# Edge blocks one stage deeper with rings of five, and the layernorm transposes one step ahead of their readers

## What was changed

The blocks' rings of gathered rows and of one-hot matrices have five slots instead of four, and GpSimd gathers block k+1 at item "edge k" where it gathered block k. The second item of a block ("edge_exp", ScalarE alone) becomes "edge_half", in which VectorE also weights the rows and builds the one-hot matrices, as it did in "edge" before. Node and row numbers are copied out of the records ("records"), so that the records' room can be used again; three blocks are gathered ahead of "edge 0" instead of four. In the order, "edges" and "rows" come later, `h1_t` comes before the last "up" of the next group, `h2_t` before the last tile's "down", and "context" after two tiles of "down" instead of ahead of them.

```diff
     def feed_forward_up(l, s):
-        put(1.05 * tiles(s) / GT, "h2_t", l, s)
         for f in range(FB):
+            if f == FB - 1 and s >= 1 and l < LAST:
+                put(1.05 * tiles(s - 1) / GT, "h1_t", l + 1, s - 1)
             put(1.7 * tiles(s) / GT, "up", l, s, f)
...
     def keys(l, s):
-        put(1.05 * tiles(s) / GT, "h1_t", l, s)
         put(3.5 * tiles(s) / GT, "keys", l, s)
...
         if s >= 1:
+            turn("h1_t", 0, s - 1)
             keys(0, s - 1)
...
                 put(0.0, "ln2", l, s)
-                if l < LAST:
+            for i in range(tiles(s - 1)):
+                if i == 2 and 2 <= s < NGR and l < LAST:
                     context(l + 1, s - 2)
-            for i in range(tiles(s - 1)):
+                if i == tiles(s - 1) - 1 and s < NGR:
+                    turn("h2_t", l, s)
                 feed_forward_down(l, s - 1, i)
...
-    edges_at = sorted_half + 1.45 * EC + 10.0
+    edges_at = sorted_half + 1.5 * EC
     beside.append((edges_at, ("edges",)))
-    beside.append((edges_at + 25.0, ("rows",)))
+    beside.append((edges_at + 18.0, ("records",)))
+    beside.append((edges_at + 30.0, ("rows",)))
...
-        inside = edges_at + 45.0 <= at <= added - 20.0 and sum(b <= i for b in between) % 2 == 1
+        inside = edges_at + 50.0 <= at <= added - 20.0 and sum(b <= i for b in between) % 2 == 1
...
-        if 2 <= k <= NB + 1:
-            blocks.append(((k + 0.5) * apart, ("edge_exp", k)))
+        if k <= NB + 2:
+            blocks.append(((k + 0.5) * apart, ("edge_half", k)))
...
-        g_ring = [arena[:, ga + i * TE * ROW:ga + (i + 1) * TE * ROW] for i in range(4)]
+        g_ring = [arena[:, ga + i * TE * ROW:ga + (i + 1) * TE * ROW] for i in range(NG)]
...
-                elif stage == "edge" and 4 <= at[0] < NB:
-                    e.wait_ge(e_full[1], at[0] - 3)
-                    gather(at[0])
+                elif stage == "edge":
+                    k, = at
+                    if k == 0:
+                        e.wait_ge(d_rows, 16 * 8)
+                        for j in range(EARLY, NG):
+                            gather(j)
+                    elif 4 <= k < NB - 1:
+                        e.wait_ge(e_full[1], k - 3)
+                        gather(k + 1)
...
+                elif stage == "records":
+                    e.wait_ge(d_recload, 16)
+                    e.tensor_copy(node.bitcast(I32), rec[:, :, 0].bitcast(I32))
+                    e.tensor_copy(row, rec[:, :, 1]).then_inc(rec_set, 1)
...
                 elif stage == "edge":
                     k, = at
...
-                    if 3 <= k <= NB + 2:
-                        weigh(k - 3)
                     if k >= 2:
                         e.wait_ge(e_full[0], k - 1)
...
+                elif stage == "edge_half":
+                    k, = at
...
+                    if k >= 3:
+                        weigh(k - 3)
                     if k < NB:
                         one_hot(k)
                         one_hot_T(k)
```

More of the change, by code:

```diff
@@ L137, in build_program @@
         put(0.0, "ln2", l, 1)
-        for f in range(FB):
-            put(1.7, "up", l, 0, f)
+        feed_forward_up(l, 0)
         for s in range(1, NGR + 1):
@@ L199, in build_program @@
             order.append(blocks.pop(0)[1])
-        whole = item[0] != "down" or item[3:] == (0, 0) or item[3] % 2 == 0 and item[4] == 0
+        whole = item[0] not in ("down", "h2_t") or item[0] == "down" and item[3] % 2 == 0 and item[4] == 0
         while beside and beside[0][0] <= at and (whole or beside[0][1] != ("sort", COUNT_STEP)):
@@ L290, in build_program @@
         ACC = max(NT * ROW, 13000)
+        NG = 5
         acc = sb("acc", [P, ACC])
-        arena = sb("arena", [P, max(3 * SLOTS + 4 * TE * ROW + 4 * TE * R + 4 * BLK // 2, 8448 + PAIRS * GT * R)])
+        arena = sb("arena", [P, max(2 * SLOTS + NG * TE * (ROW + R) + 4 * BLK // 2, 8448 + PAIRS * GT * R)])
         as3 = sb("as3", [P, NT * 3 * HG], BF16)
@@ L370, in build_program @@
         tid_i = cum[0:TP, 16:16 + 2 * TJ].bitcast(I32)
-        rec = arena[:, 0:3 * SLOTS].rearrange("p (n k) -> p n k", k=3)
-        ga = 3 * SLOTS
-        g_ring = [arena[:, ga + i * TE * ROW:ga + (i + 1) * TE * ROW] for i in range(4)]
-        ga += 4 * TE * ROW
-        oh_ring = [arena[:, ga + i * TE * R:ga + (i + 1) * TE * R] for i in range(4)]
-        ga += 4 * TE * R
-        ohT_ring = [arena[:, ga + i * BLK // 2:ga + (i + 1) * BLK // 2].bitcast(BF16) for i in range(4)]
[L382 to L388, removed]
+        node, row = arena[:, 0:SLOTS], arena[:, SLOTS:2 * SLOTS]
+        ga = 2 * SLOTS
+        g_ring = [arena[:, ga + i * TE * ROW:ga + (i + 1) * TE * ROW] for i in range(NG)]
+        ga += NG * TE * ROW
+        oh_ring = [arena[:, ga + i * TE * R:ga + (i + 1) * TE * R] for i in range(NG)]
+        ga += NG * TE * R
+        ohT_ring = [arena[:, ga + i * BLK // 2:ga + (i + 1) * BLK // 2].bitcast(BF16) for i in range(4)]
+        last = ga + 4 * BLK // 2
+        EARLY = 3
+        ga = 2 * SLOTS + EARLY * TE * ROW
+        rec = arena[:, ga:ga + 3 * SLOTS].rearrange("p (n k) -> p n k", k=3)
+        ga += 3 * SLOTS
+        ewT = arena[:, ga:ga + RC * P].rearrange("p (c n) -> p c n", c=RC)
+        ga += RC * P
+        rowsT, ew_hi, ew_mid, ew_lo = (arena[:, ga + i * RC * P // 2:ga + (i + 1) * RC * P // 2].bitcast(BF16)
+                                       .rearrange("p (c n) -> p c n", c=RC) for i in range(4))
+        assert ga + 2 * RC * P <= last
         ew_parts = (ew_hi, ew_mid, ew_lo)
@@ L397, in build_program @@
         ones, tri = arena[:, 8000:8000 + P], arena[:, 8000 + P:8000 + P + R]
-        g_of = lambda j: g_ring[j % 4].rearrange("p (t n) -> p t n", t=TE)
+        g_of = lambda j: g_ring[j % NG].rearrange("p (t n) -> p t n", t=TE)
         uacc = Wqkv[DEPTH % 2][:, 0:PAIRS * D].rearrange("p (q n) -> p q n", q=PAIRS)
@@ L444, in build_program @@
         d_table, d_q, d_qin = sem("d_table"), sem("d_q"), [sem(f"d_qin{i}") for i in range(3)]
-        d_g = [sem(f"d_gather{i}") for i in range(4)]
+        d_g = [sem(f"d_gather{i}") for i in range(NG)]
         d_xo, d_sw, d_swin = sem("d_xo"), sem("d_sw"), [sem(f"d_swin{i}") for i in range(NSW)]
@@ L461, in build_program @@
         oh_set, ohT_set, sc_set, p_set = sem("oh_set"), sem("ohT_set"), sem("sc_set"), sem("p_set")
-        as_set, ew_set, tot_set, join_set, sw_set, wbd_zero = sem("as_set"), sem("ew_set"), sem("tot_set"), sem("join_set"), sem("sw_set"), sem("wbd_zero")
+        as_set, rec_set, ew_set, tot_set, join_set, sw_set, wbd_zero = sem("as_set"), sem("rec_set"), sem("ew_set"), sem("tot_set"), sem("join_set"), sem("sw_set"), sem("wbd_zero")
         lg_set, pbd_set = sem("lg_set"), sem("pbd_set")
@@ L490, in build_program @@
         qn_of = lambda s: gT[0:R, 2000:2000 + GT * D] if s == END else qn
-        gathered = lambda j: (d_g[j % 4], 16 * TE * (j // 4 + 1))
+        gathered = lambda j: (d_g[j % NG], 16 * TE * (j // NG + 1))
         sc_of = lambda j: esc[:, j % 2 * TE * HG:(j % 2 + 1) * TE * HG]
@@ L718, in gather @@
                     e.indirect_dma_start(g_of(j)[:, i, :], None, table_d,
-                                         bass.IndirectOffsetOnAxis(ap=rec[:, TE * j + i, 0:1].bitcast(I32), axis=0))\
-                        .then_inc(d_g[j % 4], 16)
+                                         bass.IndirectOffsetOnAxis(ap=node[:, TE * j + i:TE * j + i + 1].bitcast(I32),
+                                                                   axis=0)).then_inc(d_g[j % NG], 16)
             step(e.memset(ident[:, :], 0.0))
@@ L750, in _ @@
                                              r3[:, f, :], None).then_inc(d_rec, 16)
-                elif stage == "edges":
-                    e.wait_ge(d_recload, 16)
+                elif stage == "records":
+                    e.wait_ge(rec_set, 1)
                     e.wait_ge(d_table, 16 * NGR)
-                    for j in range(min(4, NB)):
+                    for j in range(EARLY):
                         gather(j)
-                elif stage == "edge" and 4 <= at[0] < NB:
-                    e.wait_ge(e_full[1], at[0] - 3)
-                    gather(at[0])
+                elif stage == "edge":
[7 more added lines that the diff above has]
+                        gather(k + 1)
         @block.scalar
@@ L889, in _ @@
                         e.dma_start(ohT_ring[j % 4][R:P, :], weight_parts(j)).then_inc(rows_in(j)[0], 16)
-                elif stage == "edge_exp":
+                elif stage == "edge_half" and 2 <= at[0] <= NB + 1:
                     j = at[0] - 2
@@ L1077, in one_hot @@
             def one_hot(j):
-                e.tensor_tensor(oh_ring[j % 4].rearrange("p (t r) -> p t r", t=TE),
+                e.tensor_tensor(oh_ring[j % NG].rearrange("p (t r) -> p t r", t=TE),
                                 bc(iota_row[:, :].unsqueeze(1), [P, TE, R]),
```

(20 more changed lines are left out.)

## The program it belongs to

```python
xn = layernorm(x)
# 1. edges: 4 heads of 64, features and scores gathered by dst, summed by src
w   = exp(-relu((a_s[src] + a_d[dst] + aw_e * edge_weight + ab) / 20))
gnn = segment_sum(w * feats[dst], src) / segment_sum(w, src)
# 2. four layers of linear attention and feed-forward
for l in range(4):
    h = layernorm(y) * ln1_g + ln1_b
    q, k, v = softmax_per_head(h @ Wq), softmax_over_nodes(h @ Wk), h @ Wv
    y = y + (q @ (k.T @ v)) @ Wo + bo
    h = layernorm(y) * ln2_g + ln2_b
    y = y + gelu(h @ W1 + b1) @ W2 + b2
x = x + gnn + y
# 3. attention over 64 slices per head on layernorm(x)
return x + slice_attention(layernorm(x))
```

## Where the time went without the edit

| what | value |
|---|---|
| median of 3 runs | 3807.09 us (3803.8 to 3818.32) |
| profiled execution, own time | 3819.63 us |
| its span | 3817.3 us |
| PE busy | 3350.2 us, 88% |
| PEld busy | 2351.7 us, 62% |
| DVE busy | 2363.6 us, 62% |
| ACT busy | 1165.9 us, 31% |
| POOL busy | 1972.8 us, 52% |
| mean granted TensorE clock | 0.946 |
| 800 record scatters (L749) | 966.6 us busy, 620.4 us idle before them |
| 880 gathers (L718) | 939.8 us busy, 531.7 us idle before them |

### One profiled run, no edit

One profiled execution on the slowest core, in us unless ns is written; L12 is line 12 of the kernel. 1 busy time (PEld: TensorE's weight loads), 2 busy tenths in 40 slices (PEclk: granted clock), 3 DMA queues, 4 the chain that ended last, 5 costly groups with the idle time before them and its releaser, 6 DMA issues.

```text
span 3817.3 us, 43891 instructions
## 1 busy us (share of the span) xinstructions
PE 3350.2 (88%) x13948; PEld 2351.7 (62%) x13948; DVE 2363.6 (62%) x6183; ACT 1165.9 (31%) x2072; POOL 1972.8 (52%) x1745
## 2 busy tenths in 40 slices
PE   6787999999899999999778888888888988779989
PEld 4565666666666666666556566665656666455557
DVE  6897889844444444444377667766656666459951
ACT  2232222333233333323223333334233342232220
POOL 2220003777777777777756666755666667410000
PEclk8998999999999999999889999999899899889989
DMA  3332111222322222322244444454444445731224
GB/s 96 106 101 81 35 38 44 41 49 40 73 45 45 45 45 41 84 40 46 53 114 129 124 118 125 130 147 132 134 134 142 128 144 130 97 70 65 78 101 154
DMA packets 226435, 338.51 MB, mean 89 GB/s; under 512 B 52502, under 2 KB 180009, under 8 KB 225956
## 3 DMA queue, kind: packets, MB, share of 16 engines
q0 software_dynamic: 67840, 119.33, 16.0%
q1 hardware_dynamic: 120452, 161.93, 13.1%
q10 hardware_dynamic: 37920, 54.45, 4.5%
HBM read 247.40 MB, written 87.29 MB: 88 GB/s over the span
## 4 chain that ended last, share of the span: by engine, by line
PE 28%; POOL 27%; DVE 20%; issue 13%; DMA 3%; another core or an unknown queue 3%; ACT 3%; DVEq 1%; SPq 0%; ACTq 0%; POOLq 0%
POOL edge_records L749 25%; PE bank_e L1646 7%; PE bank_v L1604 5%; PE bank_a L1589 5%; PE bank_v L1664 3%; PE bank_v L1754 2%; POOL arena L718 2%; DVE arena L1074 1%; DVE st L946 1%; PE bank_a L1508 1%; DVE h L970 1%; DVE acc L1313 1%; PE bank_a L1437 1%; DVE acc L1018 1%
## 5 line engine op out<-in xcount | busy, mean ns | idle before, releaser
L749 POOL DMA_INDIRECT edge_records<-acc x800 | 966.6, 1208 | 620.4 <-issue 620.4
L718 POOL DMA_INDIRECT arena<-gather_table,arena x880 | 939.8, 1068 | 531.7 <-issue 241.7
L1589 PE MATMUL bank_a<-hT,W_sb 128*128 128x500 f32 (+1 forms) x1664 | 721.5, 585 | 61.7 <-ACT hT L768 48.8
L1604 PE MATMUL bank_v<-W_sb,gT 128*125 128x256 f32 x3200 | 750.3, 388 | 2.6 <-issue 2.5
L1604 PEld LDWEIGHTS bank_v<-W_sb,gT 128*125 128x125 f32 x3200 | 602.2, 192 | 117.0 <-issue 28.7
L1589 PEld LDWEIGHTS bank_a<-hT,W_sb 128*128 128x128 f32 x1664 | 319.8, 195 | 390.7 <-issue 307.5
L1646 PE MATMUL bank_e<-arena 128*125 128x260 f32 x1760 | 479.3, 418 | 2.8 <-DVE acc L1313 2.0
L768 ACT ACTIVATE gT<-bank_a,cols 128x500 f32<-128x500 f32 (+1 forms) x416 | 273.3, 661 | 334.7 <-PE bank_a L1589 288.9
L1646 PEld LDWEIGHTS bank_e<-arena 128*125 128x125 f32 x1760 | 335.4, 201 | 55.7 <-DVE acc L1313 3.6
L1074 DVE TENSOR_TENSOR arena<-arena 128x1024 f32<-128x1024 f32 x220 | 269.2, 1224 | 137.1 <-issue 68.2
L768 ACT ACTIVATE hT<-bank_a,cols 128x500 f32<-128x500 f32 (+1 forms) x208 | 145.9, 747 | 540.5 <-PE bank_a L1437 456.5
(11 more groups left out here) (274 smaller groups left out, 4510.2 us busy)
## 6 DMA issues: line engine op xcount, KB each, us to landing
residual<-xs SPq DMA_DIRECT2D x60, 500.0 KB
xs<-residual SPq DMA_DIRECT2D x60, 500.0 KB
arena<-edge_rows ACTq DMA_DIRECT2D x220, 125.0 KB
queries<-qT_out SPq DMA_DIRECT2D x48, 500.0 KB
qT_in<-queries ACTq DMA_DIRECT2D x39, 500.0 KB
arena<-gather_table,arena POOLq DMA_INDIRECT x880
edge_records<-acc POOLq DMA_INDIRECT x800
slice_weights<-arena SPq DMA_DIRECT2D x12, 1000.0 KB, 5.0
```

Source lines behind the costliest of these rows:

```text
L718: e.indirect_dma_start(g_of(j)[:, i, :], None, table_d, bass.IndirectOffsetOnAxis(ap=rec[:, TE * j + i, 0:1].bitcast(I32), axis=0))\
L749: e.indirect_dma_start(rec_d, bass.IndirectOffsetOnAxis(ap=pos_i[:, f:f + 1], axis=0), r3[:, f, :], None).then_inc(d_rec, 16)
L1589: o = e.matmul(b[:, 0:n], W[:, k, f * P:(f + 1) * P], hv[:, k, 0:n], start=k == 0, stop=k == KC - 1)
L1604: o = e.matmul(b[0:R, i % 2 * D:(i % 2 + 1) * D], gv[:, f, i * R:(i + 1) * R], W2_sb[:, f * D:(f + 1) * D], start=False, stop=f == FB - 1 ...
```

## A guess before measuring

TensorE was taken to bound the kernel, busy 3350.2 us of 3817.3 us. Sum: 3807 - 30 (before the edge blocks) - 30 (transposes) - 35 (edge blocks) + 3 (copies), about 3715 us; range 3645 to 3785 us.

## Measured

The edit cost 3.5% of the run time.

The changed kernel takes 3941.49 us (median of 8 runs, 3930.96 to 3949.8) against 3806.89 us on the same chip: a ratio of 1.0354, 95% interval 1.0334 to 1.0373. It is slower by about 135 us.

A forecast was written before the change was run, and what follows sets the result against it.

The forecast's parts named there:

- what an edge block would gain: Edge blocks' first matmul waits 127.8 us for VectorE's accumulations or without named releaser; 35 us of that credited as gain.
- The risk: Edge blocks: shorter distance from weighting to sum costs 0.5 us in each of 220 blocks; slower by over 0.5%: chance 0.09.
- The fifth slot and the earlier gathers: Edge blocks: fifth slot and later weighting remove most of VectorE's 88.6 us of waits for exponents and gathers.
- The transposes one item ahead of their readers: Layers: hides most of TensorE's waits for ScalarE's evictions, 48.8 us at "up" and 34.1 us at "keys", except layer 0's keys.
- the earlier transposes catch VectorE unready: Layers, part of the slower case (chance 0.09): earlier h2 transposes find VectorE unready, 4 us in each of 39 groups.
- The 30 us before the edge blocks: Before the edge blocks: later "rows" lets layer work, including the earlier layers' gains, fill TensorE's record wait; 30 us gained.
- the 30 us of the transposes: Further gain from hiding eviction waits at "up" and "keys", beyond the half already counted before the edge stretch: 30 us.
- The later "rows": Before the edge blocks: "rows" comes 35 us later, so TensorE fills its 23.3 us wait for edge records with layer work.

## Looking back

### Why the prediction was wrong

**Main cause.** The kernel went from 3806.89 to 3941.49 us (a ratio of 1.0354) because VectorE's weighting of the gathered rows was moved from the start of a block's first item, where VectorE did it before waiting for TensorE, into the second item, behind the accumulations of the block before. With the weighting alone put back, the kernel took 3849.54 us against 3833.89 us of the old kernel on that chip, a ratio of 1.0037; with the weighting alone moved in the old kernel, the ratio is 1.0391. The one-hots in the second item add 0.8 points; with both back, the rest of the change gives 0.9959. Against that kernel, the changed one needs 127.1 us more for the edge blocks: 92.1 us of idle TensorE, and 35.0 us in which the matmuls, all but one the same in number, are busy for longer at a granted clock of 0.91 instead of 0.93. Why the clock was lower was not tested.

**The step that failed: what an edge block would gain.** I credited 35 us of the 127.8 us that a block's first matmul waited, because a fifth gather slot and a later weighting would free VectorE of waits for gathers and exponents. They did: the wait for gathers, 31.1 us, went, and the idle time that still stands ahead of the weighting, 145.2 us, ends with VectorE's reads of row numbers and not with exponents. But the sum matmul's wait for the weighting, which did not show before, came to 199.8 us, and 47.7 us without a named releaser: 247.5 us where there had been 2.8 us, 1.1 us for each of 220 blocks. The first matmul's wait fell by 89.4 us (127.8 to 38.4 us). So the waits of a block's matmuls grew by 155 us where I had counted 35 us off. In time the place of weighting and one-hots costs about as much: 1.0354 less 0.9959 are 4.0 points, some 150 us.

**The risk was named but mis-sized and mis-shaped.** I had written that the weighting now ends only half a block ahead of its reader, and priced it as 0.5 us a block, in an unlikely case, for layernorms that fall between the halves. Layernorms do cost: in the changed kernel's trace 11 of the 220 weightings have one just ahead of them, and 56.9 of the 199.8 us fall to their sums. But a layernorm isn't needed. In 156 blocks no layer work at all stands between, only what every block has: after TensorE's sums come accumulation (0.42 us), score addition (0.17 us), 0.80 us in which VectorE reads row numbers, and weighting (1.26 us) in a row before the next sums may start. These have 99.9 us; the other 53, nearly all with other layer work, 43.0 us. Moving the reads behind the weighting and the one-hots, with nothing else changed, lowered the ratio from 1.0354 to 1.0157, so their place makes 2.0 points of the loss, which I had not counted at all. Before the change the weighting stood ahead of the accumulations, a whole block before its reader.

**The fifth slot and the earlier gathers.** That they free VectorE was right, that this frees TensorE isn't shown. With the layers' order and the later items alone, VectorE stood 42.1 us for gathers and the ratio was 0.9976 (0.9951 to 1.0002); with the fifth slot and the earlier gathers added, weighting and one-hots in their old place, it stood 2.4 us, and the ratio was 0.9959 (0.9944 to 0.9975).

**The transposes one item ahead of their readers.** I had said that this hides most of the wait for their eviction. Right: "keys" waited 7.4 us instead of 34.1 us, and the 48.8 us of "up" fell off the list. I had also named as a risk that the earlier transposes catch VectorE unready, 4 us in each of 39 groups, 156 us in all. That did not come: the transposes waited 49.3 us for VectorE's layernorms instead of 42.3 us.

**The 30 us before the edge blocks and the 30 us of the transposes.** Wrong as a gain of time. With the layers' order alone in the old kernel the time was 3812.95 us against 3833.89 us, a ratio of 0.9955 or about 17 us. Ahead of the edge stretch the layers run into GpSimd's scatters, the last of which starts between 1887 and 1896 us in every run: the wait there grew from 23.3 to 63.1 us. In the stretch the waits of the blocks' first matmul grew from 127.8 to 175.1 us as the layers' waits went. TensorE's idle time there was 208.7 us before and 1424.80 - 1208.18 = 216.6 us with the layers' order alone.

**The later "rows", to fill the wait for the edge records with layer work.** It filled it, and gained nothing that can be measured: with the layers' order and the later places of edges, rows and blocks the wait was 35.5 us, and the ratio 0.9976 (0.9951 to 1.0002) against 0.9955 (0.9933 to 0.9976) without the later places. The edge stretch then had 142 fewer matmuls than the kernel before, but was only 13.0 us shorter, with 225.7 us of idle TensorE. That fits a stretch paced by the blocks' own chain through VectorE; which part of that chain paces it was not isolated.

### What to carry to other kernels

Before moving an item to a later place in an engine's order, write down the whole round between two engines: what must end on one before the other may go on, and what stands ahead of that in the order. A stage is only deeper if its reader moves too; here the producer moved by half a block and the reader stayed, which took slack away from VectorE and TensorE (the sum matmul waited 247.5 us where it had waited 2.8 us) and gave it to gathers and exponents, where less waiting gained no time that could be told from noise. And look for what a removed wait runs into: here the layers' waits went, and the wait for GpSimd's last scatters, which did not move, grew from 23.3 to 63.1 us.

### What the runs showed of the hardware

In this kernel, reading two row numbers into VectorE's registers cost little where longer work was still queued on the engine, and stalled it where none was. The trace has each read as a load of 304 ns, a register operation of 190 ns and a check of 23 ns (medians). In the kernel before, one-hots of 0.67 and 0.35 us stood ahead of the reads, and the weighting followed them mostly with no idle time:

```profile
2534.53 0.67 DVE L1078 TENSOR_TENSOR arena<-iota_row,arena 128x500 f32<-128x500 f32 x1
...
2535.12 0.35 DVE L1084 TENSOR_SCALAR arena<-arena,iota_part 125x512 bf16<-125x512 bf16 x1
...
2535.48 1.23 DVE L1074 TENSOR_TENSOR arena<-arena 128x1024 f32<-128x1024 f32 x1
```

Idle time of VectorE that ends with the reads sums to 22.9 us over the 220 blocks there. Behind a score addition of 0.17 us, as in the changed kernel, the next instruction started 0.80 us after the addition had ended, again and again, and the sum is 174.3 us; with the reads moved behind weighting and one-hots it is 10.5 us. Moving them there, with no instruction taken out, was worth 2.0 points of the time.
